# A round's last exponential moved ahead of its GELUs in a one-core decoder layer, with a fold, a mix copy and a tail reordered

### What is the reference?

```python
x = layernorm(x + sparse_attention(x))     # 16 heads; the kept keys are the highest of x @ Wi
x = layernorm(x + ssm(ctx, z=x))           # selective scan, below
x = layernorm(x + moe(x))                  # 8 experts, the best 2 kept, below

def ssm(hidden, z, ...):
    u = silu(causal_conv(in_proj(hidden))) # 256 channels
    delta = softplus(dt_proj(dt_lo))       # B_t, C_t, dt_lo are projections of u
    dA = exp(delta[..., None] * A)         # A = -exp(A_log), 16 states
    state = state * dA + (delta * u)[..., None] * B_t
    y = sum_n(state * C_t) + D * u
    return y * silu(z)

def moe(x):
    gates = top-2 of softmax(x @ router_w + router_b), made to sum to 1
    expert_out = gelu(x @ expert_w[e] + expert_b[e])
    return (sum_e gates[e] * expert_out[e]) @ out_w + out_b
```

### Which lines change?

In program order, with no instruction added or dropped:

- ScalarE: in rounds r = 10 to 14, `exp_unit(4r + 5)` stands ahead of the four GELUs and not behind them. `copy_mixed` stands behind `exp_unit(4r + 3)` and not ahead of it. `fold_low(0)` stands behind `exp_unit(2)` and the copy of `ho_r`.
- TensorE: `fold(0)` stands ahead of `queries(3)`. The expert pair (5, 2) leaves the last round; its first four matmuls stand behind the last sums of the scan, its last two behind `y_turns(3)`; `gated_sum(5, 2)` stands behind the pair (5, 3).
- VectorE: `mix(5, 1)` stands behind `moments2(3)`.
- GpSimd: `add_bias(3)` stands ahead of the reciprocal root of tile 5.

```diff
--- before.py
+++ after.py
@@ -534,8 +534,8 @@
             delta_proj(1)
             queries(1)
             queries(2)
+            fold(0)
             queries(3)
-            fold(0)
 
             pe.wait_ge(onehot_ok, 1)
             pe.wait_ge(prep_ok, 1)
@@ -770,13 +770,15 @@
                     sum_paired(2 * r - 1)
                 if r == 13:
                     router(2)
-                if r >= 10:
+                if 10 <= r < 15:
                     expert_pair(r - 10, 2)
             sum_paired(STEPS - 2)
             sum_direct(STEPS - 1)
+            expert_pair(5, 2, 0)
+            y_turns(3)
+            expert_pair(5, 2, 1)
+            expert_pair(5, 3)
             gated_sum(5, 2)
-            y_turns(3)
-            expert_pair(5, 3)
             gated_sum(5, 3)
             mixed_turn(5)
             x2_turn(3)
@@ -914,7 +916,6 @@
             act.wait_ge(seg_ok, 1)
             exp_unit(0)
             exp_unit(1)
-            fold_low(0)
             act.wait_ge(xsel_mm, 1)
             act.wait_ge(spl_ok, 2)
             sel_in = psA[:, 1, 0:HC * B * SLOTS].rearrange("p (k b s) -> p k b s", k=HC, s=SLOTS)
@@ -925,6 +926,7 @@
             exp_unit(2)
             act.wait_ge(L["ho"], 16)
             act.copy(ho_r[:, :, :], s_ho[:, :, :]).then_inc(ho_ok, 1)
+            fold_low(0)
 
             def block_keys(part):
 
@@ -1019,8 +1021,6 @@
                     act.mul(mTn[:, :], psA[0:NH, 2, 384:512], -1.0).then_inc(mTn_ok, 1)
                 if r >= 12:
                     norm3(r - 12)
-                if r >= 11:
-                    copy_mixed(r - 11)
                 if 0 <= first < NT:
                     act.wait_ge(shift_mm, first + 1)
                     if first >= 1:
@@ -1037,6 +1037,8 @@
                 if r == 3:
                     act.wait_ge(eb_ld, 32)
                     act.copy(ho_eb[BIAS:P, :], eb_in[BIAS:P, :]).then_inc(eb_ok, 1)
+                if r >= 11:
+                    copy_mixed(r - 11)
                 if r == 13:
                     norm2(2)
                 if 0 <= fourth < NT:
@@ -1059,6 +1061,8 @@
                     act.copy(PT[:, :, :].rearrange("p (m j) s -> p m (j s)", m=2), psA[0:SC, 0:2, :]).then_inc(pT_ok, 1)
                 if r == 4:
                     copy_sums()
+                if FIRST <= r < 15:
+                    exp_unit(4 * r + 5)
                 if r >= FIRST:
                     for q in range(4):
                         gelu(r - 10, q)
@@ -1066,7 +1070,7 @@
                     gate_exp(0)
                 if r in (7, 9):
                     norm2((r - 7) // 2)
-                if r < 15:
+                if r < FIRST:
                     exp_unit(4 * r + 5)
                 if r == 0:
                     fold_high(1)
@@ -1426,9 +1430,9 @@
             residual3(4)
             mix(5, 0)
             gated(3)
-            mix(5, 1)
             residual2(3)
             moments2(3)
+            mix(5, 1)
             norm2(3)
             x2_low(3)
             residual3(5)
@@ -1564,8 +1568,8 @@
                     rstd(mv3, ve3, rs3, t, rs3_ok, mv3_ok)
                     shifts(mv3, rs3, nm3, t, nm3_ok, rs3_ok)
             rstd(mv2, ve2, rs2, 6, rs2_ok, mv2_ok, 2)
+            add_bias(3)
             rstd(mv3, ve3, rs3, 5, rs3_ok, mv3_ok)
-            add_bias(3)
             rstd(mv3, ve3, rs3, 6, rs3_ok, mv3_ok)
             rstd(mv3, ve3, rs3, 7, rs3_ok, mv3_ok)
```

### What does the profiler show before the change?

How to read it: one execution, slowest core, us unless ns; L and a number is a source line. 1 busy time by engine, 2 the same in 40 slices (tenths; PEclk the granted TensorE clock), 3 DMA queues, 4 the chain that set the end, 5 groups by cost and what they waited for, 6 DMA issues and landing times.

```text
span 240.9 us, 3515 instructions
## 1 busy us (share of the span) xinstructions
PE 212.2 (88%) x1064; PEld 159.4 (66%) x1064; DVE 216.3 (90%) x392; ACT 167.8 (70%) x315; POOL 175.4 (73%) x193
## 2 busy tenths in 40 slices
PE   8789897987898999987996888999798998989991
PEld 5233386764666786664775576979696887878861
DVE  5799997999989999999999999689997999975993
ACT  2896967978795787777746576687868678715730
POOL 4349548999997999976997799986999659522202
PEclk9999999999999999999999999999999999999999
DMA  6995673496337183141606260505443320000001
GB/s 247 382 386 188 164 147 77 129 131 175 82 104 167 56 122 115 59 131 45 161 15 136 40 170 30 151 1 100 77 102 75 75 80 0 22 3 22 22 1 44
DMA packets 21912, 25.49 MB, mean 106 GB/s; under 512 B 1715, under 2 KB 19635, under 8 KB 21764
## 3 DMA queue, kind: packets, MB, share of 16 engines
q1 hardware_dynamic: 20998, 23.57, 38.8%
q10 hardware_dynamic: 896, 1.71, 1.9%
HBM read 24.08 MB, written 1.20 MB: 105 GB/s over the span
## 4 chain that ended last, share of the span: by engine, by line
DVE 25%; PE 16%; ACT 6%; issue 6%; POOL 3%; POOLq 0%; DVEq 0%; ACTq 0%
DVE psS L1199 7%; DVE prods L1208 4%; DVE s_wk L1340 4%; PE psS L651 3%; PE psA L631 2%; PE psS L411 2%; PE psA L632 2%; PE psA L638 2%; ACT psS L817 2%; ACT L990 2%; POOL dBu L1487 1%; DVE s_x L1248 1%; DVE s_wk L1338 1%; ACT s_xT L990 1%; DVE s_ctxT L1311 1%
## 5 line engine op out<-in xcount | busy, mean ns | idle before, releaser
L1487 POOL TENSOR_TENSOR dBu<-Bb,du 128x512 f32<-128x512 f32 x64 | 80.6, 1280 | 16.2 <-DVE psS L1199 10.3
L1199 DVE TENSOR_TENSOR_SCAN psS<-psS,dBu 128x512 f32<-128x512 f32 x64 | 78.0, 1221 | 5.6 <-ACT psS L817 5.2
L817 ACT ACTIVATE psS<-delta,aneg 128x256 f32<-128x256 f32 x128 | 55.4, 468 | 12.8 <-DVE prods L1208 12.4
L1208 DVE TENSOR_TENSOR prods<-psS,Cb 128x512 f32<-128x512 f32 x64 | 43.0, 673 | 0.0
L1497 POOL TENSOR_TENSOR psm<-prods 128x512 f32<-128x512 f32 x31 | 40.3, 1301 | 2.7 <-DVE prods L1208 2.7
L411 PE MATMUL psS<-psm,s_pkC 128*128 128x256 f32 x124 | 32.2, 382 | 2.5 <-POOL psm L1497 2.5
L631 PE MATMUL psA<-ew_hi,x2h 128*128 128x512 f32 x60 | 26.4, 441 | 1.9 <-ACT s_xT L990 1.3
L411 PEld LDWEIGHTS psS<-psm,s_pkC 128*128 128x128 f32 x124 | 22.5, 190 | 6.4 <-POOL psm L1497 3.2
L1462 POOL TENSOR_SCALAR ve<-mv 128x1 f32<-128x1 f32 (+1 forms) x20 | 4.1, 203 | 28.5 <-DVE mv L1230 18.5
L632 PE MATMUL psA<-ew_lo,x2h 128*128 128x512 f32 x60 | 23.7, 395 | 0.0
L638 PE MATMUL psA<-ew_hi,x2l 128*128 128x512 f32 x58 | 18.2, 395 | 0.0
(11 more groups left out here) (236 smaller groups left out, 480.5 us busy)
## 6 DMA issues: line engine op xcount, KB each, us to landing
Bb<-bc_rows SPq DMA_DIRECT2D x16, 512.0 KB, 7.6
Cb<-bc_rows SPq DMA_DIRECT2D x16, 512.0 KB, 5.7
s_xT<-in_xT SPq DMA_DIRECT2D x2, 512.0 KB, 9.4
dBu<-in_ew SPq DMA_DIRECT2D x2, 512.0 KB, 10.9
s_x<-in_x SPq DMA_DIRECT2D x1, 1024.0 KB, 13.2
out<-th SPq DMA_DIRECT2D x8, 128.0 KB, 1.7
s_pkC<-in_pkC ACTq DMA_DIRECT2D x1, 579.5 KB, 5.6
prods<-in_ew SPq DMA_DIRECT2D x1, 512.0 KB, 7.0
```

What stands on the lines that cost most here:

```text
L817: ins = act.activation(ring(i)[:, h * S:(h + 1) * S], delta[:, e, b * S:(b + 1) * S], ACT.Exp, scale=aneg[:, n:n + 1])
L1199: dve.tensor_tensor_scan(ring(i), ring(i), dBu[:, s % 2, j * 512:(j + 1) * 512], 0.0, ALU.mult, ALU.add).then_inc(scan_ok, 1)
L1208: dve.tensor_tensor(prods[:, s % 2, j * 512:(j + 1) * 512], ring(i), Cb[:, r % 2, (i % 4) * 512 % TOK:(i % 4) * 512 % TOK + 512], ALU.mult ...
L1487: pool.tensor_tensor(dBu[:, e, cols].rearrange("p (h l) -> p h l", h=2), Bb[:, r % 2, cols].rearrange("p (h l) -> p h l", h=2), du[:, e, b ...
```

### How fast was the old version?

| | |
|---|---|
| time, median of 2 runs | 244.62 us |
| the profiled execution's own time | 242.67 us |
| its span | 240.9 us |
| VectorE (DVE) busy | 216.3 us, 90% |
| TensorE matmul (PE) busy | 212.2 us, 88% |
| GpSimd (POOL) busy | 175.4 us, 73% |
| ScalarE (ACT) busy | 167.8 us, 70% |
| granted clock of TensorE | 0.999 |
| scans, L1199 | 64, 1221 ns each |
| products with C, L1208 | 64, 673 ns each |
| products with B, L1487 | 64, 1280 ns each |
| half-unit exponentials, L817 | 128, 468 ns each |
| GELUs, L990 | 597 ns each |

### What was predicted before the run?

VectorE was taken as nearly full in rounds eleven to fifteen. 1.2 + 0.5 + 1.3 - 2.5 gave 0.5 us less than 244.62; with the lower run at 242.98, the forecast was 243.7 us, range 240.9 to 246.4.

### Faster or slower?

Change in run time: +4.7%.

The kernel after takes 255.31 us (median of 11 runs, 254.01 to 260.83) against 245.82 us before (10 runs, 242.53 to 247.65). The ratio is 1.0473, with a 95% interval of 1.0418 to 1.0528: slower by nearly 5%. The profiled execution took 255.31 us with a span of 253.5, against 240.9. The kernel before spreads with its granted clock: of seven runs, two of 242.73 and 243.09 us had 0.998 and three of 247.63 to 247.67 had 0.965, which is why its median lies above the profiled 242.67.

A forecast was written before the change was run, and what follows sets the result against it.

The forecast's parts named there:

- The start of the chain: Moved exponential on ScalarE: it waits for a late VectorE product, so the first GELU comes about 2.8 us later.
- The step that failed: Rounds eleven to fifteen: the GELU delay costs 2.5 us in the fifteenth, while the rounds keep 0.5 us of gain.
- The term for the fifteenth round: TensorE, full until the last sums, gets the first GELU about 2.8 us later: 2.5 us lost on the chain.
- The term for the other rounds: VectorE's scans: the freed 2.00 us wait mostly comes back as a wait for the next exponential, leaving 0.5 us gain.
- the way to the other side: Late GELUs hold up TensorE, mix copy and second layer norm; VectorE waits in three rounds: 247.5 us, no own chance.
- its likeliest case: Whole kernel: a time within 2%, neither faster nor slower by more, chance 0.87.
- The start: Third scan's 1.39 us wait for ScalarE, before the fold's second copy: with that copy later, 1.2 us gained.
- The tail: Behind the last sums: gating about 1.0 us earlier, some 0.3 us showing from the comparison; 1.3 us gained together.
- some 0.3 us of the comparison: Tail on VectorE: the comparison loses 1.1 us, but last GELUs hang on TensorE, so only some 0.3 us show.

### Why was the prediction wrong?

The main cause is the exponential put ahead of the GELUs. Taken out of the changed kernel, it leaves 244.95 us where the full change takes 255.31; put alone into the kernel before, whose runs then were 242.73 to 248.02 us, it makes 260.7 us. The mix copy back in its old place leaves 256.17 us, so that is not the cause; whether its new place gains anything is not settled.

**The start of the chain was foreseen.** The prediction said that the moved exponential has to wait for a late product of VectorE and that the first GELU of the round comes about 2.8 us later. In the eleventh round the wait was 2.01 us and the GELU came 2.87 us later against the scans.

**The step that failed: the delay was charged once, and the rounds were given a gain.** The prediction took 2.5 us for the delay in the fifteenth round and let the other rounds keep 0.5 us, as the 2.00 us wait of one scan would mostly come back as a wait of the next. The term for the fifteenth round was about right: its first GELU came 2.9 us later against the scans, TensorE waited 2.51 us for it, and up to the last gating 3.14 us were lost against the kernel before, 3.85 against the changed kernel with none moved. The term for the other rounds was not: in place of a gain of 0.5 us, 10.7 us were lost from the first scan of the twelfth round to that of the sixteenth. Three of these four rounds lose, 3.62, 5.06 and 2.23 us; in each TensorE waits 2.5 to 3.5 us for a GELU. In the fourth it has no wait of over 1 us, and nothing is lost. With the exponential moved in the eleventh round only, the kernel takes 249.19 us, 4.2 more than with none moved, and that round's stretch of scans is 4.1 us longer. That the other rounds pay in the same way is read from the trace of the changed kernel and was not tried one by one. In the changed kernel VectorE's first scan goes from 1.42 us earlier than before at the twelfth round to 9.24 later at the sixteenth; the last gating is 12.38 later. The profile before had the sign of it: from 144 to 230 us TensorE was busy for 80.8 of 86 us, and the expert pairs behind the eleventh and the fifteenth round's first GELUs had waited only 0.64 us each, so a GELU that comes 2.8 us later meets little slack. Stretch, its length, matmul busy time, granted clock, DMA share and GB/s, before:

```profile
144.00:230.00 86.00, 80.82 (x437) 1.00 0.23 54
```

**The way of the loss.** The four GELUs of a round are not one block of work. The third and fourth need expert pairs that wait for a PSUM bank the first ones set free, so a late first GELU makes the last one late too, plus TensorE's own time. Behind the last one come the table load and the next exponential, then the operations of the first norm. In the eleventh round the last GELU before stood at 149.75 and after at 152.74, 3.0 us later although the scans ran 1.4 us earlier. VectorE then waited 2.84 us for that exponential and 2.04 us for the gating input behind it, where before it had waited 2.00 and 0.55. In the thirteenth round the same gating input was awaited for 3.63 us, and in the fourteenth the split activations behind the second norm for 3.41. The prediction had named this as the way to the other side, but at 247.5 us and outside its likeliest case.

**What it left out: the clock.** Two of the waits, 3.53 and 3.37 us, and one of 2.51 have TensorE at a granted clock of 0.50 behind them, for about 3 to 7 us while it is busy. The six matmuls of the first pair then take until the GELU at 151.02, 2.9 us from their start, against 1.7 before. With multiplications by zeros filling these waits the clock stayed at 1.00 there, and two rounds lost 4.8 instead of 8.7 us, but the low clock came behind another wait, and the kernel took 253.38 us. So by these traces the late GELUs carry the larger part of those two rounds' loss and the clock 3.9 us of it; for the whole kernel the share of the clock is not settled, since 253.38 and 255.31 us are not apart by more than their intervals. The Trainium skill (TensorE: Matmul & The Clock Gate, "What's actually happening") states that an idle TensorE goes to 1.2 GHz and a busy one to 2.4. The trace agrees, with 0.50 behind the 3.53 us wait and 1.00 ahead of it. From 118 to 120 us the clock was 0.50 too, and TensorE's longest wait in the 15 us ahead was 1.17 us.

**The start: 1.2 us forecast, 1.4 found.** With the fold's second copy behind the third exponential, the third scan starts without its wait of 1.39 us, and the first scans of the third to the twelfth round run 1.4 us earlier. This is one execution: with the exponential back in place they ran 1.84 us earlier at the third round and 0.53 at the twelfth, and the time, 244.95 us, is not apart from that of the kernel before (ratio 0.9908 to 1.0044).

**The tail: 1.3 us forecast, about 0.4 found.** With the exponential back in place, the scans of the last round start as before (0.02 us apart) and the gating behind the last sums 0.69 us earlier, where 1.0 was counted. The comparison fell from 1.39 to 0.28 us; the bias addition on GpSimd, which had run beside it, now ended before it. But the last weightings then waited 0.30, 0.41 and 0.40 us for GELUs, that is 1.11 in all, and the last norm ended 0.43 us earlier. The prediction had said that only some 0.3 us of the comparison would show; none did. The Trainium skill (SBUF — State Buffer, "Who interferes with whom") states that a VectorE instruction with two SBUF inputs contends with a GpSimd instruction that reads SBUF. The comparison is of that kind, and 1.39 against 0.28 us agrees. The addition before, which began 0.19 us ahead of that comparison:

```profile
222.76 1.43 POOL L1475 TENSOR_TENSOR s_x<-th,s_ob 128x512 f32<-128x512 f32 x1
```

**Open.** Why the moved exponential costs more in the kernel before (260.7 us) than with the other reorderings around it (255.31 us) was not tested. In the traces 1.7 us of it are the start, whose gain up to the twelfth round is 1.42 us in one and a loss of 0.24 in the other. From there to the sixteenth round's first scan 14.4 us are lost with the exponential alone moved, 12.5 in the changed kernel with the mix copy back in its old place, and 10.7 in the changed kernel, so the place of the copy may have a part in it. The first of these had the clock at 0.50 throughout the 5 us from 150 to 155, where the changed kernel was back at 1.00 from 152.

### What carries over to other kernels?

An operation put ahead of a group on an in-order engine delays the whole group by its own time and by its wait; look up when its input is made, and who waits for the group's first result. Charge that delay in every round in which the waiting engine has no slack, not only in the last: here each such round cost 2.2 to 5.1 us where the one charged was forecast at 2.5. Then look at the later members' own inputs: here the group's later GELUs hung on the first through TensorE. Where the delay becomes a new wait of TensorE, look at the granted clock behind it as well.

### What did the runs show of the hardware?

The low clock does not follow each wait of a given length. Behind a wait of 2.48 us at 182.87 the changed kernel ran on at 1.00, behind one of 2.51 us at 212.05 the clock was 0.50 from 213 to 216, and in the kernel with the zeros a wait of 2.93 us had 0.72 and 0.85 behind it in the two stretches of 4 us. Nor does it need one: the same kernel with the zeros had 0.50 from 197 to 200 us, and the longest wait of TensorE in the 10 us ahead was 0.91 us.

A stretch at the low clock did not always cost time. The changed kernel had 0.50 from 118 to 120 us and its scans lost nothing. The kernel with the zeros had means of 0.62 and 0.53 in the two stretches of 4 us from 114 to 122, and its scans, 1.90 us earlier than before in the ninth round, were 0.89 earlier in the tenth.

A float32 multiplication of 256 columns by `zeros` left two matmul records, each 0.216 us behind the one before at a clock of 1.00, so 0.43 us for one; 13 of them, with the end of the last, took 5.78 us.
